# Sliding-window attention with projections beside it: one whole block per step, and the global rows' scores and exponent one step sooner

### What is the reference?

```python
def _L0_attn_ref(hidden_states, Wq, Wk, Wv, Wo):
    # HIDDEN 256, NUM_HEADS 16, HEAD_DIM 128, WINDOW_SIZE 64, NUM_GLOBAL 16, SCALING 128 ** -0.5
    q = (hidden_states @ Wq).reshape(bsz, q_len, NUM_HEADS, HEAD_DIM).transpose(0, 2, 1, 3)
    k = (hidden_states @ Wk).reshape(bsz, q_len, NUM_HEADS, HEAD_DIM).transpose(0, 2, 1, 3)
    v = (hidden_states @ Wv).reshape(bsz, q_len, NUM_HEADS, HEAD_DIM).transpose(0, 2, 1, 3)
    # mask: 0 where |q_pos - kv_pos| < 32 or q_pos < 16 or kv_pos < 16, else -inf
    scores = jnp.einsum('bhqd,bhkd->bhqk', q, k) * SCALING + mask
    attn = jax.nn.softmax(scores.astype(jnp.float32), axis=-1).astype(q.dtype)
    out = jnp.einsum('bhqk,bhkd->bhqd', attn, v)
    return out.transpose(0, 2, 1, 3).reshape(bsz, q_len, NUM_HEADS * HEAD_DIM) @ Wo

# x is 1 x 1024 x 256 float32; _bit_quant makes each weight -1, 0 or 1
x = x + _L0_attn_ref(_layernorm(x), Wq, Wk, Wv, Wo)
x = x + gelu(_layernorm(x) @ _bit_quant(w1).T + b1) @ _bit_quant(w2).T + b2
```

### What was edited?

Each step now has at most one block, and each block runs whole within one step; before, V, Q and OG blocks were split over steps, next to G0, G1, PT or one another. The order of the blocks changes with it: in the phase `a = 0` Q0 comes ahead of K1, and G0 and G1 stand one step earlier (3 and 5); in the phase `a = 1` PT comes ahead of Q0 (step 2), and the two parts of OG run together in step 4, ahead of V0. The exponent of the global rows moves on ScalarE from step 0 of `a = 1` to step 7 of `a = 0`, with its bias on VectorE from step 7 to 6 and the reciprocal of its sums from step 1 to 0. The first copy of values (`outside`) is issued one step later. The total work is the same.

```diff
--- before.py
+++ after.py
@@ -57,23 +57,23 @@
 
 
     BESIDE = (((("K0", 0, 6),),
+               (("Q0", 0, 6),),
                (("K1", 0, 6),),
-               (("Q0", 0, 6),),
+               (("G0", 0, 1),),
                (("V0", 0, 4),),
-               (("G0", 0, 1), ("V1", 0, 1)),
-               (("V1", 1, 4),),
-               (("G1", 0, 1), ("Q1", 0, 2)),
-               (("Q1", 2, 6),)),
+               (("G1", 0, 1),),
+               (("V1", 0, 4),),
+               (("Q1", 0, 6),)),
               ((("K0", 0, 6),),
                (("K1", 0, 6),),
+               (("PT", 0, 1),),
                (("Q0", 0, 6),),
-               (("PT", 0, 1), ("V0", 0, 2)),
-               (("V0", 2, 4), ("OG", 0, 1)),
-               (("OG", 1, 2), ("V1", 0, 2)),
-               (("V1", 2, 4), ("Q1", 0, 3)),
-               (("Q1", 3, 6),)))
-
-    LASTB = ((), (), (), (("PT", 0, 1),), (("OG", 0, 1),), (("OG", 1, 2),), (), ())
+               (("OG", 0, 2),),
+               (("V0", 0, 4),),
+               (("V1", 0, 4),),
+               (("Q1", 0, 6),)))
+
+    LASTB = ((), (), (("PT", 0, 1),), (), (("OG", 0, 2),), (), (), ())
     PARTS = {"K": 6, "Q": 6, "V": 4, "G": 1, "P": 1, "O": 2}
 
     def order(beside):
@@ -339,7 +339,7 @@
                     if s == 2 and loads:
                         sp.wait_ge(s_wsp, p * 2 + a + 2)
                         load(p * 2 + a + 3, 1 - a)
-                    if projects and s in (4 + a, 7):
+                    if projects and s in (5 + a, 7):
                         outside(s == 7, 1 - a, vs(p, a, 0))
 
             sp.wait_ge(s_z, 3)
@@ -585,7 +585,7 @@
                         outcopy(p, a, 0)
                     if s == LAG and not (p is 0 and a == 0):
                         outcopy(p - 1 + a, 1 - a, 1)
-                    if a == 1 and s == 0:
+                    if a == 0 and s == 7:
 
                         act.wait_ge(s_gm, p * 4 + 4)
                         nc.scalar.activation(ge[:, :], ge[:, :], ACT.Exp, bias=gb[:, :], scale=scg[:, 1:2],
@@ -861,7 +861,7 @@
                         prepares(2)
                     if s == 2 and not splits:
                         prepares(5)
-                    if a == 1 and s == 1:
+                    if a == 1 and s == 0:
 
                         dve.wait_ge(s_ge, p + 2)
                         V.reciprocal(gri[:, :], grs[:, :]).then_inc(s_gr, 1)
@@ -882,7 +882,7 @@
                     if a == 0 and s == 5:
                         dve.wait_ge(s_gm, p * 4 + 2)
                         V.tensor_scalar(scg[:, 1:2], scg[:, 0:1], -1.0, None, ALU.mult).then_inc(s_gm, 1)
-                    if a == 0 and s == 7:
+                    if a == 0 and s == 6:
                         dve.wait_ge(s_pjlo, others(p, a, names.index("G1")) + 1)
                         V.scalar_tensor_tensor(gb[:, :], gmn[:, 0:1], gmn[:, 1:2], scg[:, 0:1], ALU.min,
                                                ALU.mult).then_inc(s_gm, 1)
@@ -1152,10 +1152,8 @@
 
             def bank_read(p, a, names, i):
 
-                if i == 0 and a == 0:
+                if i == 0:
                     pe.wait_ge(s_vlo, vs(p, a, 0))
-                elif i == 0:
-                    pe.wait_ge(s_pjlo, others(p, a, 0) - 1)
                 elif i == 1:
                     pe.wait_ge(s_pjlo, others(p, a, 0))
                 elif names[i - 2][0] == "K":
@@ -1189,7 +1187,8 @@
                 elif name == "PT":
                     global_transposes(i % 2)
                 else:
-                    global_output(first, i % 2)
+                    global_output(0, i % 2)
+                    global_output(1, i % 2)
 
             def looplay(h, src):
                 pe.wait_ge(s_am, h + 1)
```

### What did one profiled run look like?

How to read it: one execution, slowest core, us unless ns; L and a number is a source line. 1 busy time by engine, 2 the same in 40 slices (tenths; PEclk the granted TensorE clock), 3 DMA queues, 4 the chain that set the end, 5 groups by cost and what they waited for, 6 DMA issues and landing times. The chain is left out here.

```text
span 402.0 us, 12389 instructions
## 1 busy us (share of the span) xinstructions
PE 343.4 (85%) x4307; PEld 257.1 (64%) x4307; DVE 280.3 (70%) x897; ACT 228.1 (57%) x611; POOL 178.5 (44%) x205
## 2 busy tenths in 40 slices
PE   0674988979899899999999989998956699997796
PEld 0352757656776766776677676676746488994275
DVE  5963786768778778778868878877764039727762
ACT  1343675758668677767867767776775100135840
POOL 3240537263736637565573663756497600203000
PEclk9996998999999999999999999999995599999999
DMA  8501556354645436445364543634433600000002
GB/s 251 155 19 51 114 80 116 72 112 80 127 96 109 104 72 138 100 91 120 71 134 95 108 105 75 140 60 82 87 78 58 217 15 2 2 0 2 0 28 79
DMA packets 97099, 34.58 MB, mean 86 GB/s; under 512 B 75184, under 2 KB 96816, under 8 KB 97072
## 3 DMA queue, kind: packets, MB, share of 16 engines
q1 hardware_dynamic: 96256, 33.84, 39.5%
q10 hardware_dynamic: 816, 0.39, 0.4%
HBM read 11.67 MB, written 1.05 MB: 32 GB/s over the span
## 5 line engine op out<-in xcount | busy, mean ns | idle before, releaser
L1088 PE MATMUL pj<-xT,wsp 128*128 128x512 f16 x384 | 99.2, 389 | 9.2 <-DVE v L759 6.7
L1088 PEld LDWEIGHTS pj<-xT,wsp 128*128 128x128 f16 x384 | 34.0, 99 | 42.8 <-DVE v L759 10.6
L1095 PE MATMUL pj<-wsp,xT 128*128 128x128 f16 x768 | 53.0, 222 | 7.2 <-DVE v L759 4.8
L462 POOL CAST ot<-of 128x512 f32 (+3 forms) x32 | 19.5, 610 | 85.5 <-ACT of L562 85.5
L1095 PEld LDWEIGHTS pj<-wsp,xT 128*128 128x128 f16 x768 | 45.3, 99 | 13.0 <-DVE v L759 9.4
L1127 PE MATMUL oo<-pt,v 128*128 128x128 f16 (+1 forms) x384 | 43.1, 222 | 7.2 <-DMA pt<-ph 7.2
L1300 PE MATMUL pj<-wo_sp,ot 128*128 128x256 f16 x384 | 43.8, 278 | 2.3 <-POOL ot L465 2.3
L1127 PE MATMUL oo<-pt,vext 80*128 80x128 f16 (+1 forms) x384 | 43.9, 224 | 0.0
L546 ACT ACTIVATE ss<-ss,mn 128x208 f32<-128x208 f32 x64 | 26.1, 408 | 30.5 <-DVE mn L769 30.5
L1300 PEld LDWEIGHTS pj<-wo_sp,ot 128*128 128x128 f16 x384 | 38.3, 100 | 7.6 <-issue 2.5
L769 DVE CUSTOM_DVE_ANT_0 tp<-tp,mask,sc 128x208 f32<-128x208 f32 x64 | 28.1, 439 | 21.5 <-PE tp L1112 20.8
(11 more groups left out here) (149 smaller groups left out, 714.6 us busy)
## 6 DMA issues: line engine op xcount, KB each, us to landing
wo_st<-in_L_attn_Wo_dram SPq DMA_DIRECT2D x1, 2048.0 KB, 11.4
vext<-v SPq DMA_DIRECT2D x32, 64.0 KB, 2.1
wst<-in_L_attn_Wk_dram SPq DMA_DIRECT2D x15, 128.0 KB, 2.4
wst<-in_L_attn_Wq_dram SPq DMA_DIRECT2D x15, 128.0 KB, 2.3
wst<-in_L_attn_Wv_dram SPq DMA_DIRECT2D x15, 128.0 KB, 2.5
vext<-v SPq DMA_DIRECT2D x32, 48.0 KB, 2.0
x_sb<-_attn_hidden_states_dram SPq DMA_DIRECT2D x2, 512.0 KB, 5.3
vext<-v SPq DMA_DIRECT2D x32, 32.0 KB, 2.1
```

The source lines that it names most:

```text
L462: nc.gpsimd.tensor_copy(o[:, 0, :], of[:, quad, lo:512]).then_inc(s_ohi, 1)
L1088: last = mm(bk[bank], wsp[:, a, lw, m, c, :], xT[:, c, lx, i * 512:(i + 1) * 512], start=n == 0, stop=n == len(passes) - 1)
L1095: last = mm(bk[bank][:, t * P:(t + 1) * P], xT[:, c, lx, (i * 4 + t) * P:(i * 4 + t + 1) * P], wsp[:, a, lw, MV, c, :], start=n == 0, stop ...
```

### What were the times without the change?

| what | value |
|---|---|
| median of 3 runs | 404.79 us (403.19 to 407.66) |
| profiled execution: time, span | 403.66 us, 402.0 us |
| granted TensorE clock, mean over the span | 0.962 |
| TensorE (PE) busy | 343.4 us (85%) |
| VectorE (DVE) busy | 280.3 us (70%) |
| ScalarE (ACT) busy | 228.1 us (57%) |
| GpSimd (POOL) busy | 178.5 us (44%) |
| stretch 30 to 294 us (264 us), busy | PE 240.79, DVE 201.40, ACT 183.40, POOL 139.92 us |

### Did it help?

Change in run time: +0.45%.

| what | before | after |
|---|---|---|
| median of 42 runs each | 405.98 us | 407.17 us |
| ratio | | 1.0045, 95% interval 1.0026 to 1.0063 |
| profiled execution: time, span | 403.66 us, 402.0 us | 406.72 us, 405.0 us |
| granted TensorE clock, mean | 0.962 | 0.962 |
| VectorE busy | 280.3 us | 288.0 us |

The account below looks back on a forecast made before the run. The prediction took TensorE to bound the loop over the heads, with 1.5 us saved in each of seven pairs: 404.8 - 10.5 = 394.3 us, range 388.5 to 402.5 us.

Parts of the forecast that it names:

- What bounds the loop, and what the change removes: Loop over heads: TensorE bounds, busy 31.10 of 33 us; most of five waits on PSUM reads, 2.15 us a pair, go.
- What stands against it: Short steps (G0, G1, PT) and the global rows' exponent in step 7: 0.6 us of waits left a pair.
- The exponent on ScalarE as the strongest danger: Step 7: exponent delays Q1's read and first two tiles' transposes; new waits 2.9 us a pair, 410 us; slower over 1%: 0.06.
- The size of the gain: Loop over heads: 1.5 us saved a pair, over seven pairs 10.5 us.
- The last phase "gets nothing": Last phase: no blocks of projections to hide behind, so no gain was counted there.

### Why was the prediction wrong?

The names: in each pair of heads (phases a = 0 and a = 1 of 8 steps) TensorE works beside the attention on blocks of the projections (K0, K1, Q0 and so on) and of the global rows (PT, OG); "a wait" is TensorE's idle time in front of one.

**What bounds the loop, and what the change removes: right.** The forecast read from the trace that TensorE loses about 2.15 us in a pair of heads at five places, where a block follows another within a step and its PSUM bank is still being read. After the change the blocks at these places start without idle time. The sum was a little high: its 0.77 us in front of Q1 came from an early pair, in the three steady pairs it was 0.53 to 0.66 us and all five 1.9 to 2.0 us.

**What stands against it: the step that failed.** The forecast left 0.6 us a pair for new waits, looked for them on ScalarE and VectorE in the short steps, and did not follow the moves on SyncE and beside GpSimd. The new waits were 2.3 to 2.4 us a pair (7.1 us in three pairs, against 5.8 us of the old ones before), and a pair grew from 33.6 to 34.08 us instead of shrinking by 1.5 us. The main cause of the slower kernel is that these new waits are longer than the five that went, and they come from two moves that look harmless in the diff.

1. *The first copy of the edge values is issued one step later.* This puts four DMAs of values, about 2.5 us of issue on SyncE, behind the transpose of step 6 of the phase a = 1 and together with two more, so that the first transpose of the next phase goes out 2.0 us after its data are ready (112.43 against 110.45 us), before the change 0.25 us after; TensorE waits 0.95 to 1.33 us for it in step 3. Put alone into the kernel before, this one edit made it 1.7% slower (410.29 us, two of three steady pairs 1.1 us longer). In the changed kernel, the two last copies moved behind that transpose brought 398.69 us, 0.986 of the kernel before. So the cause is shown from both sides, by making the copies late and by taking two of them out of the transpose's way. The second is not an undoing: the first copy waits for the low part of V0, which the change computes a step later, and stayed where the change puts it. It gave back the most of all single edits, part of it by way of the second cause.

2. *The bias of the global rows moves from step 7 to step 6 on VectorE.* There it meets GpSimd's split of the next head's weights. An operation on 64x1 elements, 0.21 us long in six of eight executions before, took 0.9 to 1.6 us in seven of eight and ended with GpSimd's, and it held up the next tile's softmax, ScalarE's exponent of the global rows and the read of Q1's bank behind it; K0 and K1, the first two blocks of the phase a = 1, then waited up to 0.28 and 0.77 us. The same value computed with one tensor input took 0.26 us beside the same GpSimd operation, the pair fell by 1.0 us and the kernel to 401.95 us, 0.995 of the kernel before. The rise of VectorE's busy time from 280.3 to 288.0 us is for the most part this instruction (2.3 to 9.3 us in eight executions): time in which it was blocked, not work. The Trainium skill, page SBUF — State Buffer, section "SBUF: two separate sides", says that a VectorE operation with two SBUF inputs and a GpSimd operation that reads SBUF exclude each other for a whole instruction. By that rule the trace agrees: with two tensor inputs 1.23 us, with one 0.26 us.

The two are not additive: with the two copies moved, VectorE and GpSimd stood differently to each other and the bias was not blocked in the steady pairs, so that this edit alone brought 1.6 us a pair. Together with the exponent cut to 16 of its 1024 columns and the last phase's list as before it brought 1.8 us.

**The exponent on ScalarE as the strongest danger: half right.** The forecast named as the way to 410 us that the exponent, now ahead of the read of Q1's bank, makes ScalarE late. It is in the chain that holds K1 (cut to 16 columns, it gave back 0.9 to 1.0 us a pair), but its place in step 7 cost K1 almost nothing once the bias was not blocked: with the full exponent there and the bias computed from one tensor input, K1 waited 0.2 us in one early pair and not in the others. The late first transpose, which the forecast put down to the exponent, came from SyncE's queue: with the short exponent TensorE still waited 0.95 to 1.28 us for it.

**The size of the gain: too large by a third.** With both causes out of the way (the two copies moved, steady pairs of 32.38 to 32.53 us), the pair is 1.1 us shorter than before, not 1.5 us. Two waits stand there that weren't there before: PT for GpSimd's division, 0.36 us, and K0 for GpSimd's split of the weights, 0.22 to 0.33 us, together the 0.6 us that the forecast allowed; the old waits were 0.1 to 0.3 us smaller than it took them to be, and the rest stays open. In the changed kernel a pair without its listed waits is 0.1 us longer than before (31.7 against 31.6 us); this stays open too.

**The last phase "gets nothing": it lost 1.65 us.** The forecast gave the last phase no gain and no loss. In the last pair PT one step sooner puts ScalarE's read of it ahead of the copy that GpSimd waits for, and independently VectorE is blocked for 1.3 us in a weight's low part by GpSimd's division, which now starts ahead of it. From the start of the last pair to the first output projection the changed kernel takes 41.01 us, with the last phase's list as before 41.02 us, with the short exponent alone 41.09 us, with both (and the copies moved) 39.38 us, the kernel before 39.36 us. That VectorE's blocking is the second cause is read from the trace (1.75 us instead of 0.49 us) and wasn't tried by itself.

### What carries over to other kernels?

When blocks move by a step, list everything that is tied to them, also what one queue only issues: a DMA that nobody waits for yet can stand ahead of one on which TensorE waits three steps later, and its price here was the issue time of the copies ahead (3.7 us for six), which made the transpose 2.0 us late. Put the transfers with the nearest deadline first in the queue. And look at what runs on GpSimd at the new place of every small VectorE operation: one with two SBUF inputs took up to 1.62 us beside a GpSimd instruction of 1.64 us, one with a single tensor and scalars 0.26 us.

### What did the runs show of the hardware?

- A VectorE operation of 64x1 elements took 1.23 us instead of 0.21 us when it started 0.42 us into a GpSimd tensor_tensor of 128x768, and ended with it to 0.01 us. Busy time in a profile can be time blocked: its mean went from 0.28 to 1.16 us for the same form.
- The other order was seen too: where a VectorE operation with two SBUF inputs (L828, 0.49 us) started 0.16 us ahead of GpSimd's division of 64x1024, the division took 2.07 us, and 1.89 us where it started first.
- One plain DMA of edge values (L313 to L321) stands in SyncE's queue for 0.59 to 0.66 us, a transpose for 1.25 us; the six copies ahead of the transpose in the changed kernel are 3.7 us of queue.
